# Where the value weighting of a causal attention step stands in TensorE's slot

**Trace summary.** One profiled execution on the slowest core, in us unless ns is written; L12 is line 12 of the kernel. 1 busy time (PEld: TensorE's weight loads), 2 busy tenths in 40 slices (PEclk: granted clock), 3 DMA queues, 4 the chain that ended last, 5 costly groups with the idle time before them and its releaser, 6 DMA issues.

```text
span 1342.4 us, 19818 instructions
## 1 busy us (share of the span) xinstructions
PE 1216.0 (91%) x6720; PEld 671.4 (50%) x6720; DVE 905.8 (67%) x1328; ACT 649.9 (48%) x1357; POOL 532.1 (40%) x778
## 2 busy tenths in 40 slices
PE   6799889999999999989999898998998898999867
PEld 5445325554455533544445454554554454545545
DVE  5665676567855778766787768878765776776333
ACT  3165676555745566545544434444343553544311
POOL 1242331153313555135333575533236544345443
PEclk9899999999999999998979899997997898799978
DMA  7735554653457364474434545356356226225040
GB/s 218 230 110 173 144 126 118 195 153 91 120 152 211 97 171 101 124 203 112 111 81 137 181 119 140 83 168 173 89 159 198 58 74 182 58 63 148 18 125 32
DMA packets 142063, 176.09 MB, mean 131 GB/s; under 512 B 31476, under 2 KB 65908, under 8 KB 141964
## 3 DMA queue, kind: packets, MB, share of 16 engines
q1 hardware_dynamic: 141964, 174.83, 47.0%
HBM read 97.14 MB, written 76.55 MB: 129 GB/s over the span
## 4 chain that ended last, share of the span: by engine, by line
PE 68%; DVE 10%; DMA 6%; POOL 5%; ACT 5%; issue 4%; SPq 3%; POOLq 0%; DVEq 0%; ACTq 0%
PE st L928 12%; PE o L945 12%; PE d L75 10%; PE d L76 8%; PE d L77 8%; PE s L915 6%; DVE row_max L680 3%; DMA k_rows<-qk_parts 3%; ACT probs L833 2%; DMA tmp<-recs_dram 2%; PE s L955 2%; PE d L1006 2%; PE d L969 2%; POOL stage_lo L555 2%; DVE s L678 1%
## 5 line engine op out<-in xcount | busy, mean ns | idle before, releaser
L833 ACT ACTIVATE probs<-st 128x512 f32<-128x512 f32 (+3 forms) x1024 | 480.9, 518 | 484.1 <-PE st L928 479.7
L680 DVE TENSOR_REDUCE row_max<-s 128x2 f32<-128x1024 f32 (+3 forms) x512 | 519.4, 1020 | 85.1 <-PE s L915 75.5
L928 PE MATMUL st<-q_rows,k_rows 50*128 50x512 f32 (+3 forms) x1024 | 376.4, 432 | 26.9 <-ACT probs L833 16.0
L915 PE MATMUL s<-k_rows,q_rows 48*128 48x512 f32 (+3 forms) x1024 | 336.9, 428 | 18.7 <-DMA k_rows<-qk_parts 10.5
L928 PEld LDWEIGHTS st<-q_rows,k_rows 50*128 50x128 f32 x1024 | 171.7, 196 | 315.9 <-ACT probs L833 209.7
L945 PE MATMUL o<-probs,v_all 128*17 128x512 f32 (+3 forms) x2048 | 244.6, 551 | 13.9 <-POOL probs L620 13.8
L915 PEld LDWEIGHTS s<-k_rows,q_rows 48*128 48x128 f32 x1024 | 152.8, 196 | 29.6 <-DVE row_max L680 12.9
L678 DVE TENSOR_TENSOR s<-s,const 128x256 f32<-128x256 f32 x256 | 108.4, 423 | 60.0 <-PE s L915 58.8
L75 PE MATMUL d<-w_hi,xT_hi 128*128 128x512 f32 x296 | 128.6, 434 | 2.9 <-DVE tmp L733 1.9
L76 PE MATMUL d<-w_lo,xT_hi 128*128 128x512 f32 x296 | 119.9, 405 | 0.0
L77 PE MATMUL d<-w_hi,xT_lo 128*128 128x512 f32 x296 | 119.1, 402 | 0.0
(11 more groups left out here) (138 smaller groups left out, 1537.5 us busy)
## 6 DMA issues: line engine op xcount, KB each, us to landing
q_rows<-qk_parts SPq DMA_DIRECT2D x128, 192.0 KB, 3.7
k_rows<-qk_parts SPq DMA_DIRECT2D x128, 192.0 KB, 4.6
qk_parts<-stage_hi SPq DMA_DIRECT2D x32, 512.0 KB, 2.8
qk_parts<-stage_lo SPq DMA_DIRECT2D x64, 256.0 KB, 3.8
att_dram<-o_rows SPq DMA_DIRECT2D x64, 256.0 KB, 3.2
qk_parts<-stage_hi SPq DMA_DIRECT2D x64, 256.0 KB, 3.8
xa<-in_L_attn_x SPq DMA_DIRECT2D x32, 256.0 KB, 3.7
tmp<-att_dram SPq DMA_DIRECT2D x32, 256.0 KB
```

Source lines behind the costliest of these rows:

```text
L680: dve.reduce_max(row_max[:, v % 2, qt, first:first + 2], s_banks[:, 2 * i:2 * i + 2, 0:n], AX_X)\
L833: act.activation(probs[:, i % 2, h, q0:T], st_bank[h % 2][:, q0:T], ACT.Exp, scale=SCALE)\
L915: mm = pe.matmul(s_banks[:, bank, 0:n], q_rows[at:at + QK_ROWS, v % 3, pair, qt * P:(qt + 1) * P], k_rows[at:at + QK_ROWS, v % 3, pair, 0: ...
L928: pe.matmul(st_bank[h % 2][:, q0:T], k_rows[at:at + MAX_ROWS, v % 3, h // 2, k * P:(k + 1) * P], q_rows[at:at + MAX_ROWS, v % 3, h // 2, q ...
```

**Starting point.**

| | before |
|---|---|
| time, median of 3 | 1346.07 us |
| the profiled execution's own time | 1344.22 us |
| its span in the trace | 1342.4 us |
| TensorE matmul busy, share of the span | 1216.0 us, 91% |
| VectorE, ScalarE, GpSimd busy | 905.8, 649.9, 532.1 us |
| granted TensorE clock, mean of the span | 0.936 |
| 30 to 655 us (first layer): TensorE busy, clock | 591.26 us, 0.98 |
| 655 to 1254 us (causal masks from first to last): TensorE busy, clock | 539.41 us, 0.90 |
| in 655 to 1254 us: VectorE, ScalarE, GpSimd busy | 432.23, 271.70, 268.31 us |

**Reference program.**

```python
x = x + attn0(layernorm(x), ...)          # 32 heads of 16, full softmax
x = x + ffn0(layernorm(x), ...)
x = x + attn1(layernorm(x), wq, wk, wv, wo)
x = x + ffn1(layernorm(x), ...)

def attn1(x, wq, wk, wv, wo, n_heads=32):
    xq, xk = rotary(x @ wq.T), rotary(x @ wk.T)
    xv = x @ wv.T
    scores = einsum('bqhd,bkhd->bhqk', xq, xk) * hd ** -0.5
    scores = where(tril(ones((T, T))), scores, NEG_INF)
    probs = softmax(scores)
    out = einsum('bhqk,bkhd->bqhd', probs, xv)
    return out @ wo.T
```

**Change tried.** In slots 129 to 255 TensorE weighs the values of the step before after the third St tile and the second score pair, and no longer ahead of both. Slots 1 to 128 and slot 256 are as before. No instruction is added or taken away, and no wait changes.

```diff
                     if 0 <= s < STEPS:
                         shifted_tile(s, 1)
-                    if 0 < s <= STEPS:
+                    late = STEPS // 2 < s < STEPS
+                    if 0 < s <= STEPS and not late:
                         weigh(s - 1)
                     if 0 <= s < STEPS:
                         shifted_tile(s, 2)
                     if 0 <= j < STEPS:
                         score_pair(j, 1)
+                    if late:
+                        weigh(s - 1)
                     if 0 <= s < STEPS:
                         shifted_tile(s, 3)
```

**Effect.** Slower: a run takes 3.5% more time than it did.

The changed kernel took 1396.65 us (median of 4 runs, 1389.25 to 1398.95) against 1346.38 us (median of 4 runs) for the kernel before on the same chips: slower by 3.5%, ratio 1.0349 with a 95% interval of 1.0282 to 1.0416.

What follows compares the result with a forecast made beforehand. The prediction took TensorE to be the busiest engine in the causal stretch: 17 to 19 us lost in slots with long dense units, less 8 us of mask wait regained, leaves 11 us more, so 1357 us (1343 to 1375).

Steps and rivals of the forecast that it cites:

- a gain of 8 us in the causal slots with a short dense unit or none: Causal slots with a short dense unit or none: of 13.8 us waiting for GpSimd's mask, some 8 us come back.
- The gap at the third tile: k = 1 causal slot: TensorE stands still before the third St tile, 0.36 us plus 0.1 for the signal, 0.46.
- The weighting "still has to be done afterwards": k = 1 causal slot: the 1.05 us weighting no longer fills the gap and follows it; only the 0.46 us gap charged.
- My 17 to 19 us: Causal stretch: cost in the two thirds of slots with a long dense unit, from 26 us for 32 quads.
- my 0.81 us for four slots: Cost per four causal slots: 0.46 at k = 1, 0.25 at k = 3, 0.1 at k = 0, none at k = 2.
- The wait for the row maximum absorbs the k = 2 slot: k = 2 causal slots: the loss vanishes in the row-maximum wait, 17.9 us in 25 slots, 0.7 each.
- The strongest way that I saw to a faster kernel: Causal stretch: VectorE waits swallow tile gaps, mask wait goes whole, second score pair earlier; about 1335 us; chance of faster 0.16.

**Why the prediction was wrong.**

The direction was right and the size was wrong: I forecast 1357 us (1343 to 1375), and it was 1396.65. The forecast loss was 11 us and the measured one about 50. Most of the miss is in one term, a gain of 8 us in the causal slots with a short dense unit or none. (A k = 1 slot is one whose step handles the second of four blocks of keys, with 384 query columns; a long slot is one in which, as in the slot before it, TensorE's dense unit is neither missing nor a transpose; the others are the short slots. The mask wait is the weighting's wait for GpSimd's diagonal mask.)

**The main cause.** In the causal slots TensorE has nothing to do between the second St tile and the end of the first exponential, whose bank the third tile overwrites, and the weighting was the work that filled this time. Putting only the third tile ahead of the weighting, with the second score pair left behind it, took 1394.28 us against 1343.40 for the kernel before beside it; putting only the second score pair ahead, with the third tile left behind the weighting, took 1345.96. So the loss comes with the third tile's place, and the weighting may stand behind the second score pair without cost. How much the later start in time costs was not isolated, for in the kernel with the third tile left behind it the weighting of a k = 1 slot began only 0.13 us later than before, against 0.96 in the changed kernel. One such effect is in the traces: in every fourth slot ScalarE copies the outputs that the weighting has finished ahead of its third exponential, and its wait for the weighting there rose from 0.5 to 17.3 us over the causal stretch. With the weighting last in the slot that wait was 30.7 us, and the ratio to the kernel before, 1.0351, was no worse than the change's 1.0349.

**The gap at the third tile: right, its two parts by luck.** I read 0.46 us for a k = 1 slot from the rows of before, as the end of the first exponential plus 0.1 less the time at which TensorE came free. The trace after shows 0.48. I had put the first exponential's end at half of the 0.87 us of the pair and added 0.1 for the signal; the trace after has 0.49 us for one exponential, as the two overlap, and the tile starts 0.05 behind its end. The two errors cancel.

**The weighting "still has to be done afterwards": under-sized.** I charged the gap alone. The weighting uses all rows of the array, and placed there it parts matmuls that had run side by side in two halves of the rows. Four of them took 0.50 us in one piece, and 0.85 in two. That made the k = 1 slot 0.83 us longer and not 0.46, the k = 3 slot 0.43 and not 0.25, and the k = 0 slot 0.36 and not 0.1. The sum over four slots came to 1.63 us, against 0.81 predicted. With the change in the 65 long slots alone the kernel took 23.7 us more. My 17 to 19 us look close to that by luck: they were for two thirds of the slots (83 of 127 carry a long dense unit), and at my 0.81 us for four slots the 65 alone would have cost 13. The price was half of the measured one.

**The wait for the row maximum absorbs the k = 2 slot: right.** That wait went from 17.9 to 4.5 us, and the long k = 2 slots kept their length (6.01 and 6.02 us).

**A gain of 8 us in the short slots: this is the step that failed.** The mask wait did go, from 13.8 to 1.0 us, even more of it than I had said. But it was no gain, and I took it for one without asking what TensorE would wait for next. With the change in these slots alone the kernel took 29.9 us more, where I had subtracted 8. Of these 62 slots 18 carry a long dense unit behind a transpose or none, so some 4 us of my cost fall on them by my prices; the other 44 I had charged nothing for. So for these slots I forecast a gain of about 4 us and missed by about 34, against 11 for the long ones: I priced what the change saves there and hardly what it costs. Two things happen there; how the 29.9 us divide between them is not isolated. First, behind a transpose ScalarE copies its result before it turns to the exponentials (0.61 us from 805.60 in the rows below), so the third tile's release comes later still. TensorE then waits with nothing to fill the time, and the weighting, which used to hide there, comes on top: the St tiles' wait for the exponentials rose from 4.3 to 20.8 us over the causal stretch with the change in the short slots alone, and to 37.5 with the whole change. Second, the granted clock is lower for longer. The clearest case is a k = 1 slot between a transpose and an output projection. TensorE's timeline in the changed kernel, with two rows of ScalarE:

```profile
805.26 0.44 PE L928 MATMUL st<-q_rows,k_rows 50*128 50x384 f32 x1
...
805.60 0.61 ACT L840 ACTIVATE xT_hi<-d 128x512 fp32r<-128x512 f32 x1
...
806.07 0.90 ACT L833 ACTIVATE probs<-st 128x384 f32<-128x384 f32 x2
...
806.64 0.56 PE L928 MATMUL st<-q_rows,k_rows 50*128 50x384 f32 x1 [0.95 <-ACT probs L833]
...
807.34 1.91 PE L945 MATMUL o<-probs,v_all 128*17 128x512 f32 x8
```

and the windows of the changed kernel there (the columns behind the busy times are the granted clock, DMA share and GB/s):

```profile
807.50:813.50 6.00, 6.00 (x18) 3.22 (x11) 1.79 (x3) 0.72 (x2) 5.04 (x8) 0.50 0.01 1
...
798.00:804.80 6.80, 6.17 (x43) 3.72 (x35) 4.92 (x9) 2.53 (x6) 3.35 (x4) 1.00 0.82 183
```

Up to 804.8 us the clock was 1.00, TensorE stood still for 0.95 us ahead of the third tile, and from 807.5 to 813.5 us the granted clock was 0.50, that is 1.2 GHz instead of 2.4. The weighting took 1.91 us instead of the 1.05 of a full-clock slot. The slot took 9.76 us; in the kernel before, where the clock there stayed at 1.00, it took 5.98. In the traces of seven kernels, one each, the clock of this slot goes with the order: in the four with the third tile ahead of the weighting there it fell to half clock (the slot took 9.76, 9.48, 9.65 and 8.73 us), and in the three with the weighting first it stayed at 1.00 (5.98, 5.71 and 5.84 us). TensorE's longest wait in it was 0.70 to 0.95 us in the four and 0.24 to 0.67 in the three. The Trainium skill, "TensorE: Matmul & The Clock Gate", section "What's actually happening", describes a gate with two ratios that follows how busy the array has been; the two levels in this trace agree with it. That the idle time is what made the clock fall is suggested by these slots, not isolated by a run.

In numbers for the whole causal layer, worked out from the two traces slot by slot (a slot counts as half clock if over 0.3 us of it were): of the 51.4 us by which the 127 causal slots grew, 29.5 came from 90 slots at full clock in both kernels, 22.2 from 10 slots that fell to half clock, 5.8 from 22 slots that ran at half clock in both, and 6.1 were given back by 5 slots that rose. Half-clock time in the causal slots went from 119 to 157 us. With the change in the long slots alone it was 113, with the change in the short ones alone 136. These are single traces; the mean granted clock over all runs says the same: 0.939 before (13 runs) and with the long slots alone (4 runs), 0.926 with the short slots alone and 0.927 with the whole change (4 runs each). So the clock loss comes with the short slots. Its share can only be estimated: half of the 38 us more at half clock is 19 us, and the mean clocks times the spans give 81 us lost before and 102 us with the change, so between a third and two fifths of the loss of about 50 us. For the short slots alone the same two ways give 8 and 20 of the 29.9 us. No kernel held the clock fixed.

**The strongest way that I saw to a faster kernel** assumed that mask waits that go, and an earlier second score pair, are worth time. The order that kept both and left the third tile alone gained nothing (1345.96 against 1343.40 us): in its trace the mask wait fell by 5.2 us and the waits of the score pairs for VectorE's maxima rose by 7.6. Whether the one caused the other is open.

**What to carry to other kernels.**

Before you move work away from a wait, look at what it was covering where it stood: a piece of independent work between a producer's launch and its consumer's release is worth the gap it fills, and its wait elsewhere may be cheaper than the hole it leaves. Ask of every wait that a change removes which wait ends next, slot type by slot type, above all where another engine has something ahead of the release. And count what a full-array matmul parts when it is placed between matmuls that share the array: here that was 0.35 us beside a gap of 0.48.

**What the runs showed of the hardware.**

- Matmuls on two halves of the array's rows overlapped where they followed each other directly, and lost that overlap when full-row ones came between them: two St tiles and a score pair took 0.50 us together, 0.84 to 0.85 with a weighting between them, whichever tile was parted.
- Two such tiles of different heads, one right behind the other, start together: 904.06 us, "x2", with 0.37 us to the next matmul, the time that one alone takes (934.29 to 934.66).
- One k = 1 slot behind a transpose fell from full to half clock for 6.8 us in each of four kernels with the third tile ahead of the weighting there (8.7 to 9.8 us long), with a wait of 0.95 us in the changed one and 0.70 in the one with the weighting last, and in none of the three others (5.7 to 6.0 us).
- At full clock, slots with the same work repeat to a few hundredths: eight k = 1 slots with a dense unit of 12 matmuls took 4.97 to 5.01 us before and 5.81 to 5.84 after. A change of 0.1 us in a slot can be read there, while whole runs of one kernel lie several us apart.
